# The mask of a head fused in the slot of its own count

**Profile.** One profiled execution on the slowest core, in us unless ns is written; L12 is line 12 of the kernel. 1 busy time (PEld: TensorE's weight loads), 2 busy tenths in 40 slices (PEclk: granted clock), 3 DMA queues, 4 the chain that ended last, 5 costly groups with the idle time before them and its releaser, 6 DMA issues. The chain is left out here.

```text
span 1407.0 us, 18691 instructions
## 1 busy us (share of the span) xinstructions
PE 865.4 (62%) x4852; PEld 471.5 (34%) x4852; DVE 1210.4 (86%) x2576; ACT 982.4 (70%) x1733; POOL 996.8 (71%) x1725
## 2 busy tenths in 40 slices
PE   0002577777777666675667777767776676765094
PEld 0001233333343333343433333333333333344083
DVE  7998888999899999999958989999999999992233
ACT  5552677887787877787857777878787788872041
POOL 8996556776777878878745667777787888840436
PEclk9999965555555656566565555565556565556597
DMA  9000000000000000000010000000000000001241
GB/s 234 0 0 10 21 16 12 5 16 1 16 1 16 1 1 16 1 1 1 0 31 16 2 15 16 1 16 1 12 0 1 12 1 1 1 0 56 73 115 38
DMA packets 44771, 27.31 MB, mean 19 GB/s; under 512 B 29012, under 2 KB 42715, under 8 KB 44274
## 3 DMA queue, kind: packets, MB, share of 16 engines
q1 hardware_dynamic: 43218, 23.92, 6.6%
q0 software_dynamic: 1440, 2.12, 0.5%
HBM read 15.69 MB, written 4.90 MB: 15 GB/s over the span
## 5 line engine op out<-in xcount | busy, mean ns | idle before, releaser
L751 POOL TENSOR_SCALAR scored<-keys,indexer_gate,head_gate 128x256 f32<-128x256 f32 (+1 forms) x640 | 429.1, 680 | 15.2 <-DVE minus_gate L1150 12.4
L521 PE MATMUL p_turn<-ident,soft_probs 128*128 128x128 f32 x1152 | 289.6, 406 | 222.7 <-ACT soft_probs L662 219.1
L751 POOL TENSOR_SCALAR keys<-keys 128x256 f32<-128x256 f32 (+1 forms) x480 | 246.8, 533 | 244.9 <-ACT keys L609 199.2
L1009 DVE TENSOR_TENSOR_SCAN side<-side,places,ties 128x128 bf16<-128x128 bf16 (+7 forms) x256 | 372.6, 1456 | 20.6 <-ACT ties L654 19.9
L521 PEld LDWEIGHTS p_turn<-ident,soft_probs 128*128 128x128 f32 x1152 | 196.6, 204 | 347.2 <-ACT soft_probs L662 343.7
L662 ACT ACTIVATE soft_probs<-soft_probs,neg_max 128x128 f32<-128x128 f32 (+7 forms) x256 | 199.9, 781 | 46.9 <-DVE neg_max L1161 46.3
L507 PE MATMUL p_max<-k_rows,q_stack 48*128 48x512 bf16 (+3 forms) x384 | 155.5, 469 | 105.9 <-DVE neg_max L1161 98.0
L654 ACT ACTIVATE ties<-side,tie_bias 128x128 bf16<-128x128 bf16 (+7 forms) x256 | 199.2, 778 | 8.3
L1161 DVE CUSTOM_DVE_ANT_0 soft_probs<-p_max,side 128x128 f32<-128x128 f32 (+7 forms) x256 | 189.2, 739 | 13.6 <-PE p_max L510 13.0
L644 ACT ACTIVATE side<-scored,top_scored 128x128 bf16<-128x128 f32 (+7 forms) x256 | 196.4, 767 | 1.2 <-DVE top_scored L961 1.2
L673 ACT COPY turned_probs<-p_turn 128x128 f32<-128x128 f32 (+7 forms) x256 | 161.7, 632 | 5.5 <-PE p_turn L521 5.2
(11 more groups left out here) (188 smaller groups left out, 1358.0 us busy)
## 6 DMA issues: line engine op xcount, KB each, us to landing
k_rows<-in_w SPq DMA_DIRECT2D x29, 128.0 KB, 2.1
q_stack<-parts SPq DMA_DIRECT2D x96, 32.0 KB
k_rows<-parts SPq DMA_DIRECT2D x96, 32.0 KB
turned_probs<-in_x_lane SPq DMA_DIRECT2D x1, 2048.0 KB, 13.5
rope<-in_rope SPq DMA_DIRECT2D x16, 128.0 KB, 2.5
spots<-blank SPq DMA_DIRECT2D x1, 1885.0 KB, 13.5
turned_probs<-in_w SPq DMA_DIRECT2D x1, 1792.0 KB, 7.1
scored<-spots SPq DMA_DIRECT2D x3, 520.0 KB, 5.3
```

The lines of the kernel that those rows point to most:

```text
L521: last = nc.tensor.transpose(p_turn[:, at:at + P], soft_probs[:, m % SOFT_RING, j * P:(j + 1) * P], ident[:, :])
L751: last = nc.gpsimd.tensor_scalar(out_[:, c:d], in_[:, c:d], s1, s2, op0=op0, op1=op1)
L1009: nc.vector.tensor_tensor_scan(s, s, ties[:, m % TIE_RING, 0:length], places[:, hh:hh + 1], ALU.add, ALU.add).then_inc(counted, 1)
```

**Starting point.**

| | before |
|---|---|
| median of 3 runs | 1411.09 us (1408.3 to 1411.21) |
| profiled execution: time, span | 1408.78 us, 1407.0 us |
| PE (TensorE matmul) busy | 865.4 us, 62% |
| DVE (VectorE) busy | 1210.4 us, 86% |
| ACT (ScalarE) busy | 982.4 us, 70% |
| POOL (GpSimd) busy | 996.8 us, 71% |
| mean granted TensorE clock | 0.644 |

**Reference program.**

```python
# attention: B=2, T=1024, C=128, 16 heads of 8, 4 indexer heads of 32 (each serves 4 heads)
imp = sigmoid(x @ W_Iw) * sigmoid(q_I @ k_I + gate_bias) * sigmoid(head_bias)   # per head, T x T
k_t = clip(floor(64 * var(imp_masked) / avg_V), 32, 128)
sel = top k_t of each row of imp (causal, the first 4 keys always)
q, k = rotary(x @ W_q), rotary(x @ W_k)
v = (x @ W_v) * sigmoid(x @ W_gv)
scores = where(sel & causal, q @ k / sqrt(8), -1e30)
out = softmax(scores) @ v * sigmoid(x @ W_go) @ W_o
x = layernorm(x + out)
# then a mixture of 14 experts (the best one of each row) and a second layernorm
```

**Change tried.** A head's `count` and `keep` now stand between the `peak` and the `strike` of a slot, and its `soften` stands behind that `strike`, in the same slot; before, it stood behind the `peak` of the next slot. `prob` and `copy_probs` come one slot sooner too, but at the end of the slot instead of its beginning. `scores` and `turn_probs` keep their slots and their order.

```diff
--- before.py
+++ after.py
@@ -54,7 +54,7 @@
 
     units = IH * N
     heads = HG * units
-    SIDE, COUNT, SOFT, COPY = HG - 1, HG, HG + 1, HG + 2
+    SIDE, COUNT, COPY = HG - 1, HG, HG + 1
     steps = [("project", 0), ("project_copy", 0), ("rotate", 0), ("rotate_turn", 0), ("rotate_parts", 0), ("stack", 0),
              ("index", 0), ("index_copy", 0), ("logits", 0, 0), ("exp", 0, 0), ("widen", 0, 0), ("soft", 0, 0),
              ("gates", 0), ("gate_tanh", 0), ("gate_values", 0), ("spread", 0, 0)]
@@ -71,7 +71,7 @@
         t, at = divmod(slot, H)
         choosing = divmod(u, IH) if u < units else None
         nxt = divmod(u + 1, IH) if u + 1 < units else None
-        counted, softened = head(slot - COUNT), head(slot - SOFT)
+        counted = head(slot - COUNT)
         sided, copied = head(slot - SIDE), head(slot - COPY)
         if nxt and r == 2:
             steps.append(("widen", *nxt))
@@ -81,28 +81,28 @@
         for q in quarter:
             if choosing:
                 steps.append(("peak", *choosing, q))
-            if q == quarter[0] and softened:
-                steps.append(("soften", *softened))
+            if q == quarter[0] and counted:
+                steps += [("count", *counted), ("keep", *counted)]
             if choosing:
                 steps.append(("strike", *choosing, q) if q < rounds - 1 else ("edge", *choosing))
             if q == quarter[0] and counted:
-                steps += [("count", *counted), ("keep", *counted)]
+                steps.append(("soften", *counted))
         if choosing and r == HG - 1:
             steps.append(("need", *choosing))
+        if counted:
+            steps.append(("scores", *counted))
         if copied:
-            steps.append(("copy_probs", *copied))
-        if softened:
-            steps.append(("prob", *softened))
+            steps.append(("turn_probs", *copied))
         if sided:
             steps += [("side", *sided), ("tie", *sided)]
-        if counted:
-            steps.append(("scores", *counted))
-        if softened:
-            steps.append(("turn_probs", *softened))
         if nxt:
             steps.append((("logits", "exp", "soft", "spread")[r], *nxt))
             if r == HG - 1 and nxt[1] == IH - 1:
                 steps.append(("limits", nxt[0]))
+        if copied:
+            steps.append(("copy_probs", *copied))
+        if counted:
+            steps.append(("prob", *counted))
         weighed = u - 2
         if 0 <= weighed < units and r >= 2:
             steps.append(("values", *divmod(weighed, IH), r - 2))
```

**Effect.** New time over old: 1.0178, so slower.

| | before | after |
|---|---|---|
| median | 1410.56 us (10 runs, 1408.3 to 1435.06) | 1435.55 us (10 runs, 1428.7 to 1455.6) |
| ratio of the times | | 1.0178, interval 1.0142 to 1.0214 |
| profiled execution: time, span | 1408.78, 1407.0 us | 1447.69, 1445.9 us |
| DVE busy in the span | 1210.4 us | 1208.8 us |
| first to last `soften` (the heads) | 1116.1 us | 1131.0 us |

The account below looks back on a forecast made before the run. The prediction took VectorE to set the pace in the heads, busy 95% (113.96 of 120 us) against ScalarE's 79%. It summed 1411 + 13 - 10 = 1414 us, between 1398 and 1430.

Parts of the forecast that it names:

- That the change would more likely cost than gain: Whole kernel: chances 0.40 for slower by over 0.2%, 0.27 for within 0.2%, 0.33 for faster by over 0.2%.
- the price of the late edge: VectorE's waits for ties, at a unit's third count: 0.2 us more for each of 64 units, 13 us.
- That nothing but the phase moves: Heads: no instruction added or removed, ScalarE's and TensorE's orders stay; only peak and edge fall elsewhere in the ring.
- That ScalarE would wait about 3 us for the edge: ScalarE after a unit's last soften: free, it must wait about 3 us until peak, scan, keep and edge are through.
- That the first count of a unit stays covered and the third becomes tight: VectorE's counts: first has 2.9 us covering side and tie (1.9); third's ties come about 13.0 us after edge, wanted at 13.1.
- The sum: Durations from edge to third count: ties ready about 13.0 us after the edge, VectorE wanting them at about 13.1.
- The gain, 5 us each from the waits for keys and for the root of the layer norm: VectorE's waits: ScalarE's copies of keys come some 1.5 us sooner, taking 5 us from keys and 5 us from root.
- The faster side, 1396 us, for the case that ScalarE has slack enough: Ties cost nothing, most of 28 us of waits for keys, root and gates goes; faster by over 0.2% had chance 0.33.

**Why the prediction was wrong.**

The forecast was 1414 us, 3 us slower than before, between 1398 and 1430; measured were 1435.55 us, slower than the range. That the change would more likely cost than gain was right, and so was the way in which it costs. Two steps failed: the price of the late edge came out far too small, and the experts' stage, which then took about 10 us more, was put at nothing. With the heads alone (14.9 us more) the time would have been about 1425 us, inside the range; the experts carried it out.

**The main cause.** In the last slot of a unit the change put the edge (the threshold of the unit's four heads) behind a head's scan and keep. ScalarE needs the edge for its next operation and now waited for it in every unit, 76.3 us in all against 1.2. What it did afterwards stood in a chain: two operations on the edge, the square of the next unit's deviations (which in one unit of each tile also waits for GpSimd's mean), a copy, the exponential of the unit's last head; then TensorE's turn and the next unit's logits; then ScalarE again, until the ties of the unit's third head were ready for VectorE, the engine that sets the pace. With the edge alone put back ahead of the scan, the heads took 1096.9 us instead of 1131.0, and the kernel 1389.19 us. With the edge alone made late in the kernel before, they took 1135.5 instead of 1116.1; of these 19.4 us, 11.1 are waits for ties, and VectorE's own busy time grew by 9.1. The 14.9 us that the change costs in the heads can thus be split in two ways: +34.1 for the late edge and -19.2 for the rest of it, or, with the late edge taken first, +19.4 and -4.5. Most of what the rest could gain is gained only where the edge is early.

**That nothing but the phase moves: right.** VectorE's busy time was 1208.8 us against 1210.4; all the difference in the heads is waits (96.3 us of idle time in them against 79.1).

**That ScalarE would wait about 3 us for the edge: too much.** At length 768 it was 2.02 us, and 1.2 in the mean of the 64 units.

**That the first count of a unit stays covered and the third becomes tight: right.** No wait for ties stands ahead of the first count; 42.3 of the 45.6 us of waits for ties stand ahead of the third, against 18.3 before.

**The price of it, 0.2 us in each of 64 units, 13 us: the step that failed.** The waits for ties grew by 25.7 us, 0.4 us in each unit, and putting the edge back took 34.1 us off the heads. The sum had, at length 768, the ties of the third head ready 13.0 us after the edge and VectorE wanting them at 13.1, from the durations of the operations alone. Both ends of it were off. In the second unit of that tile the ties came at 16.1 us, of which 2.28 are the wait for GpSimd's mean and 0.46 a copy for the tile's output, and VectorE was there at 14.1. In the third unit no wait for the mean stood in the chain and the ties came at 13.7 us; but VectorE was there at 12.3, since its operations overlap at their ends: those of one slot add up to 5.17 us and the slot took 4.79. The two units waited 2.13 and 1.53 us. An average over all units hid this: the second units of the tiles paid 26.3 us (14.4 before) and the third 14.4 us (3.2 before), the other two little. The mean's wait, all of it in the slots of the second units, was no larger than before (23.8 us against 40.1), but it belonged in the sum. Moving the square, which waits for it, behind the exponential took both out of the chain: with the edge still late and ScalarE waiting 88.6 us for it, ties cost 13.4 us, the heads 1082.4 us, and the kernel 1375.16 us. Two waits also grew that the forecast gave no price: for the gates, whose tanh stands on ScalarE behind the same exponential (3.5 to 13.4 us, and 1.8 with the edge put back), and for scores, mostly in short tiles, where `soften` now follows its own scores in one slot (5.0 us).

**The gain, 5 us each from the waits for keys and for the root of the layer norm: right in kind, too small.** Those waits fell by 9.9 and 14.1 us, nearly to nothing. The change without its late edge gained 19.2 us in the heads.

**The faster side, 1396 us, for the case that ScalarE has slack enough** did not come about in the changed kernel. The kernel with the edge put back did this: nearly all waits for keys and root were gone, ties cost 4 us less than before, and it took 1389.19 us.

**The experts: not in the prediction at all, the other step that failed.** With 25 us by the medians and 15 in the heads, some 10 us are left. In the profiled execution the experts took 26.1 us more, as TensorE was granted 1.2 GHz for about 60 us of unbroken work and 2.4 GHz only then. The changed heads are not needed for it: with a pause of 15.4 us in the kernel before and its heads untouched, the experts ran at 1.2 GHz throughout in the profiled execution, 421 ns a product instead of 275; and the kernel before, run again, had 1407 to 1437 us. Nor do the changed heads always bring it: in an execution of the changed kernel with 16 more products on TensorE in the idle time ahead of the experts, which ended about 9 us before these began, the experts took 46.0 us and the whole 1419.82 us. That the 10 us of the medians are this is inferred, since only the profiled executions have traces. No timed run of the changed kernel as it stands was under 1428.7 us, where the heads alone would give 1425; why it was struck more often than the kernel before is open.

**What to carry to other kernels.**

When an order is turned, list for each engine what it does between two waits and add up the whole chain from the moved result to its last user, with the waits that the trace already shows in it, unit by unit and not as an average; durations alone gave 13.0 us here where it took 16.1 in one unit and 13.7 in the next. Do the same for the engine that will want the result, from start to start, as durations that overlap add up to too much. Taking two parts of a change apart in one order only can mislead: the late edge cost 34.1 us on top of the rest and 19.4 without it. A result that many steps hang on (the edge) should be made as soon as its input is there, ahead of work that has slack; and an operation that waits for a slow engine (the square) should not stand ahead of one on which another engine waits. Compare stages, not spans: the 39 us between the two profiled executions were 15 us of the change and 26 us of a clock, less 2 us by which the heads began sooner.

**What the runs showed of the hardware.**

TensorE's clock at the start of the same dense stage was not the same from execution to execution. In the kernel before it was at 2.4 GHz within some 5 us; in the changed one, with PE busy 50 of 50 us from 1355 to 1405 us, it stayed at 1.2 GHz for about 60 us, and in the kernel with the pause for 80. In the kernel before with products put ahead of the stage it lay between: the stage began at 1338.5 us, PE was busy 10 of 10 us from 1340 to 1350, and the clock there was still 0.50. The durations confirm the recorded clock: 275 and 421 ns a product. The Trainium skill, in "TensorE: Matmul & The Clock Gate", Part 1, says that activity releases the throttle after a short time of sustained work; the kernel before agrees, and the other three executions do not. The caveats in the same part say that the throttle has been seen stuck at a quarter of the clock for over 50 us, and that its recorded events can't be fully trusted. Here a low level was held for 60 and 80 us, but at half the clock, not a quarter, and the durations bear the record out.

Products placed earlier in the idle time raised the clock to 1.00 and did not keep it: in the changed kernel with these products PE was idle from about 1340 to 1348 us, and the clock was back at 0.50 in the window from 1345.
